# Attention in a one-core language-model tower: value blocks two by two, maxima products dealt by a table, late maxima at step 4

## What was changed

The two `values` blocks of a step now follow each other directly; the products of places 1 and 2 come behind both. `MAX_AT` is written out, with 48 products dealt anew. The products with M move from steps 1 and 2 to steps 0 and 1, the transposes of the keys from 3 and 4 to 2 and 3, and the transposes of the late maxima (heads 8 to 11) from step 0 to step 4; the waits on bank 7 follow the new order. The transposes of the normalised rows stay at steps 5 and 6. The second half of the normalisation on VectorE moves one step behind the first. On the DMA queue the load of the late maxima goes behind `store_h0` and `load_x`.

```diff
-LATE_MAX_AT = 0
-H0_AT = (1, 2)
-KEYS_AT = (3, 4)
+LATE_MAX_AT = 4
+H0_AT = (0, 1)
+KEYS_AT = (2, 3)
 NORM_AT = (5, 6)
...
-MAX_AT = [(1, int(s in VALUES_AT + (LAST_VALUES_AT,)), int(s in VALUES_AT + (LAST_VALUES_AT,)),
-           int(s in H0_AT + PROJECT_AT + OUT_AT), int(s in PROJECT_AT + (PROJECT_AT[2] + 1, SUMS_AT[1] - 2))) for s in range(STEPS)]
+MAX_AT = [(1, 0, 0, 1, 1), (2, 2, 0, 0, 0), (0, 0, 0, 0, 0), (1, 0, 0, 0, 0),
+          (1, 0, 0, 0, 0), (1, 0, 0, 0, 0), (1, 1, 0, 0, 1), (1, 0, 0, 0, 0),
+          (0, 0, 0, 1, 1), (1, 0, 0, 0, 0), (2, 1, 0, 1, 1), (2, 0, 0, 1, 1),
+          (0, 0, 0, 0, 0), (2, 0, 0, 0, 0), (1, 1, 1, 0, 0), (1, 0, 0, 0, 2),
+          (1, 0, 0, 1, 0), (2, 0, 0, 0, 1), (0, 1, 0, 0, 0), (0, 0, 0, 1, 1),
+          (0, 0, 0, 0, 1), (1, 0, 0, 0, 0), (2, 0, 1, 0, 0), (1, 0, 0, 0, 0)]
...
             def sequence(b, par, ahead=True, first=False, front=True, last=False):
-                load_max(b, par, 1)
                 if front:
                     store_h0(b + 2)
                 if ahead:
                     load_x(b + 3)
+                load_max(b, par, 1)
...
                                 normalise(b + 2, 0)
+                            if s == H0_AT[1] + 2 and front:
                                 normalise(b + 2, 1)
...
                             values(b - 1, 1 - par, 5, i)
-                        max_products(1 + i)
-
-
-                    if s == LATE_MAX_AT and main:
-                        if first:
-                            pe.wait_ge(a_m, 2 * b + 1)
-                        else:
-                            pe.wait_ge(v_nm, 3 * b - 1)
-                        max_transpose(b, 1)
+                    for place in (1, 2):
+                        max_products(place)
+
+
                     if s in H0_AT and front:
                         i = H0_AT.index(s)
                         if i == 1:
                             pe.wait_ge(a_h0, 2 * (b + 2) + 1)
+                        elif first and main:
+                            pe.wait_ge(a_m, 2 * b + 1)
                         elif main:
-                            pe.wait_ge(a_m, 2 * b + 2)
+                            pe.wait_ge(v_nm, 3 * b - 1)
                         h0_tiles(b + 2, i, 0)
...
                     if s in NORM_AT and front:
-                        if s == NORM_AT[0]:
+                        if s == NORM_AT[0] and main:
+                            pe.wait_ge(a_m, 2 * b + 2)
+                        elif s == NORM_AT[0]:
                             pe.wait_ge(a_kt, 2 * (b + 1) + 2)
...
+                    if s == LATE_MAX_AT and main:
+                        if not last:
+                            pe.wait_ge(a_kt, 2 * (b + 1) + 2)
+                        else:
+                            pe.wait_ge(v_nm, 3 * b - 1)
+                        max_transpose(b, 1)
...
```

More of the change, by code:

```diff
@@ L1206, in sequence @@
                             pe.wait_ge(a_x, 3 * (b + 2) + 1)
-                        elif not last:
-                            pe.wait_ge(a_kt, 2 * (b + 1) + 2)
                         else:
```

## The program it belongs to

```python
h = tok(x)                                   # token layer: gathered embeddings, Q, V, trace, W_out
h = h + attn(layernorm(h))                   # 16 sentences x 512 tokens, width 192
h = h + ffn(layernorm(h))
# attn
qkv = x @ w_qkv                              # only q and k are used
attn_score  = einsum('binh,bjnh->bijn', q, k) * 192 ** -0.5     # 12 heads of 16
attn_weight = softmax(attn_score, axis=2)
out = einsum('bijn,bjnh->binh', attn_weight, k)                 # the values are the keys
return out.reshape(B, S, W) @ w_out
```

## The kernel as it stood

| what | value |
|---|---|
| time, median of 3 runs | 1281.4 us (1280.87 to 1281.66) |
| the profiled execution: its own time, its span | 1280.39 us, 1278.7 us |
| busy share of the span: TensorE, VectorE, ScalarE, GpSimd | 89%, 71%, 56%, 31% |
| two passes in the middle (613.60 to 718.92 us) | 105.32 us |
| TensorE busy, VectorE busy, ScalarE busy in them | 99.95, 82.48, 67.69 us |
| granted clock of TensorE in them | 1.00 |
| one product for the maxima, its reduction on VectorE | 0.38 us, 0.69 us |
| one exponential on ScalarE (128 x 1024) | 1.02 us |
| TensorE's waits for a reduction (`mx`), 200 to 930 us | 8.7 us in 17 waits |

### Its profile

How to read it: one execution, slowest core, us unless ns; L and a number is a source line. 1 busy time by engine, 2 the same in 40 slices (tenths; PEclk the granted TensorE clock), 3 DMA queues, 4 the chain that set the end, 5 groups by cost and what they waited for, 6 DMA issues and landing times.

```text
span 1278.7 us, 21429 instructions
## 1 busy us (share of the span) xinstructions
PE 1143.1 (89%) x6372; PEld 649.5 (51%) x6372; DVE 902.6 (71%) x2032; ACT 721.9 (56%) x991; POOL 402.5 (31%) x407
## 2 busy tenths in 40 slices
PE   1984679999999999999999999999998879999998
PEld 0883414334444444444444444444432359998898
DVE  4887587787787777877778787787774255666553
ACT  0761306666666666666666666666665655445552
POOL 7754351120120201202012021120201148767774
PEclk8998768999999999999999999999998979999999
DMA  6217450313334143251342314313212022222311
GB/s 186 78 53 233 103 146 26 118 45 125 95 72 122 53 105 103 70 124 53 95 111 62 124 62 86 117 57 113 83 43 82 13 87 75 74 74 79 98 57 37
DMA packets 95424, 113.12 MB, mean 88 GB/s; under 512 B 14289, under 2 KB 82608, under 8 KB 95376
## 3 DMA queue, kind: packets, MB, share of 16 engines
q1 hardware_dynamic: 91408, 103.08, 27.9%
q0 software_dynamic: 3968, 9.44, 2.7%
HBM read 66.07 MB, written 44.04 MB: 86 GB/s over the span
## 4 chain that ended last, share of the span: by engine, by line
PE 43%; issue 32%; DVE 9%; POOL 5%; ACT 2%; DMA 0%; POOLq 0%; DVEq 0%; SPq 0%; ACTq 0%
PE ps L1428 8%; PE ps L1119 7%; PE ps L1438 6%; PE ps L1088 6%; PE ps L1072 4%; PE ps L1106 4%; POOL part L776 3%; PE ps L1440 3%; DVE mx L962 3%; POOL rstd L764 2%; DVE part L958 1%; PE ps L1063 1%; PE ps L636 1%; PE ps L1140 1%; DVE zc L952 1%
## 5 line engine op out<-in xcount | busy, mean ns | idle before, releaser
L962 DVE TENSOR_REDUCE mx<-ps 128x1 f32<-128x512 f32 x768 | 515.8, 689 | 157.6 <-PE ps L1088 152.1
L861 ACT ACTIVATE wide<-ps 128x1024 f32<-128x1024 f32 x384 | 380.3, 1023 | 60.4 <-PE ps L1106 58.8
L1119 PE MATMUL ps<-wide,kaug 128*32 128x512 f32 x1536 | 204.4, 608 | 1.1 <-ACT wide L861 1.1
L1088 PE MATMUL ps<-k_even,q_even 96*128 96x512 bf16 x384 | 154.6, 405 | 11.5 <-DVE mx L962 10.4
L1088 PE MATMUL ps<-wide 96*128 96x512 bf16 x384 | 148.1, 387 | 8.5 <-DVE mx L962 7.1
L764 POOL TENSOR_TENSOR rstd<-ve,half 128x2 f32<-128x2 f32 x32 | 24.8, 776 | 365.1 <-DVE ve L937 365.1
L772 POOL TENSOR_TENSOR rest<-x,part 128x512 f32<-128x512 f32 x48 | 55.7, 1161 | 241.6 <-ACT part L836 241.6
L1327 POOL TENSOR_TENSOR act_lo<-wide,act_hi 128x512 fp32r<-128x512 f32 x96 | 121.9, 1302 | 4.4 <-ACT act_hi L1361 4.4
L1428 PE MATMUL ps<-zc,w0c 128*128 128x512 f32 x480 | 121.2, 405 | 2.0 <-DVE zc L650 2.0
L1358 ACT ACTIVATE wide<-ps,b 128x512 f32<-128x512 f32 x96 | 66.8, 696 | 99.1 <-PE ps L1428 99.1
L1106 PE MATMUL ps<-wide 98*128 98x512 bf16 x384 | 114.4, 381 | 2.9 <-ACT wide L861 2.9
(11 more groups left out here) (149 smaller groups left out, 1599.3 us busy)
## 6 DMA issues: line engine op xcount, KB each, us to landing
parts_d<-part SPq DMA_DIRECT2D x48, 384.0 KB, 2.6
wide<-parts_d SPq DMA_DIRECT2D x288, 64.0 KB, 2.5
q_even<-parts_d SPq DMA_DIRECT2D x144, 64.0 KB, 2.9
k_even<-parts_d SPq DMA_DIRECT2D x144, 64.0 KB, 3.0
h_d<-h SPq DMA_DIRECT2D x16, 384.0 KB, 2.4
y_d<-z_or_y SPq DMA_DIRECT2D x16, 384.0 KB, 2.8
lnxb<-lnx_d SPq DMA_DIRECT2D x15, 383.2 KB, 3.9
lnx_d<-wide POOLq DMA_DIRECT2D x8, 384.0 KB, 11.0
```

Source lines behind the costliest of these rows:

```text
L861: act.activation(E[:, u % 2, s % 4, :, :], ps[:, 2 * (s % 2):2 * (s % 2) + 2, :], ACT.Exp, scale=SCALE).then_inc(a_exp, 1)
L962: dve.tensor_reduce(mx[:, k % NT, k // NT:k // NT + 1], ps[:, 4 + k % 2, :], AX_X, ALU.max, negate=True).then_inc(v_mx, 1)
L1088: pe.matmul(ps[:, 4 + k % 2, :], qs[par][0:ST, h, t * P:(t + 1) * P], ks[par][0:ST, h, :], start=True, stop=True).then_inc(t_mx, 1)
L1119: last = pe.matmul(ps[32 * j:32 * j + 32, 6, :], kaug[par][:, t, 4 * (u // 2) + j, :], E[:, u % 2, j, i, :], start=(t == 0), stop=(t == NT ...
```

## Expected

TensorE was taken to set the pace in the attention, through issue time and a few waits. Joining 17 us, net waits 5 us, less 2 us for bunching gave 20 us, 1261 us; the forecast said 1259 us, range 1243 to 1273 us.

## Timing with the edit

The edit saved 3.5% of the run time.

The kernel after takes 1237.0 us (median of 4 runs, 1235.2 to 1237.6) against 1281.5 us: a ratio of 0.9651, 95% interval 0.9634 to 0.9668.

The account below looks back on a forecast made before the run.

Parts of the forecast that it names:

- The waits that the moved steps remove: TensorE's waits for the late maxima and normalised rows: 9.6 + 13.2 us removed, most of it expected to come back.
- The new waits in the chain through bank 7: Steps 2 to 5, transposes waiting for ScalarE's copies: new waits of 1.3 us a pass, 18 us.
- the net: Waits removed by the moved steps less new waits in the bank 7 chain: 5 us gained.
- The joined blocks, put at 17 us by 0.18 us a step: Joining two value blocks saves about 0.1 us of run-out and 0.08 us, in each of 96 steps: 17 us.
- the bunched products: Products for the maxima closer at steps 1, 11 and 15 to 17, held by the 0.69 us reduction: 2 us more.
- The danger named: Joining saves only 8 us; chain and bunched reductions cost 2.4 us a pass over waits removed: about 1290 us; slower 0.09.

## Looking back

### Why the prediction was right in direction and half as large as the gain

The main cause of the gain is the moved steps: with them alone the kernel took 1250.0 us, 31.4 of the 44.5 us. In its trace passes 0 to 14 are 23.5 us shorter and the last pass 6.3 us; the part behind the attention, which the change does not touch, is 2.7 us shorter too, and the part ahead of it 0.9 us longer. The joined blocks and the new deal of the products together brought the other 13.0 us (1250.0 to 1237.0 us).

- **The waits that the moved steps remove, put at 22.8 us, were mis-sized; this is the step that failed.** The forecast took them from the profile's list of TensorE's waits: 13.2 us in front of the transposes of the normalised rows and 9.6 us in front of those of the late maxima, 1.63 us a pass. Read from start to start, the waits of steps 0 and 2 to 5 were 2.55 us a pass. Where nothing waits, a block of scores, with which a step begins, costs 0.44 us, a product for the maxima 0.22 us, four transposes 0.44 us, a half of the products with M 0.65 us. Without waits steps 0, 3, 4 and 5 of the kernel before are then 1.10 us each and step 2 is 2.18 us; they took 1.93, 1.26, 1.21, 2.24 and 2.49 us, so 0.83 + 0.16 + 0.11 + 1.14 + 0.31 us were waits. The two listed waits, in steps 0 and 5, thus cost 1.97 us and not 1.63 us, and the other three, 0.58 us together, stand in no row of the list. The list counts idle time from the modelled end of a pipelined matmul:

```profile
623.81 0.38 PE L1088 MATMUL ps<-wide 96*128 96x512 bf16 x1
625.12 0.66 PE L1063 MATMUL ps<-ident,z_or_y 128*128 128x128 f32 x4 [0.93 <-DVE z_or_y L946]
625.61 0.60 PE L1106 MATMUL ps<-q_even,k_even 98*128 98x512 bf16 x2
```

The product starts at 623.81 us and lasts 0.38 us, the transposes start at 625.12 us, and 0.93 us is listed; an undisturbed successor would have started 0.22 us after the product, so that wait cost 1.09 us. The Trainium skill, in "Perfetto Trace Analysis", section "Identifying the Most-Contended Engine", says that the busy share of matmuls is no good measure of how close TensorE is to its limit, because pipelined instructions look smaller in the trace. Here busy time misleads too, though the record of this product is longer, not smaller, than what it costs where nothing waits: 0.38 us against 0.22 us.

- **The new waits in the chain through bank 7, put at 1.3 us a pass, were near.** This is the chain of transposes that share one PSUM bank and wait for ScalarE's copies. By the same reading steps 2 to 5 of the kernel with the moved steps alone hold 0.16 + 0.11 + 0.38 + 0.34 = 0.99 us (the list shows 0.3 us of it, 3.3 us in eleven passes); the first two are those of the old steps 3 and 4, moved with the transposes of the keys. In the whole kernel, where step 2 has no product, it is 1.21 us. So the terms removed and new were sized by two different readings, the first too low and the second about whole, and the net came out at 0.33 us a pass. It was 2.55 - 0.99 = 1.56 us with the moved steps alone, and passes 0 to 14 got 23.5 us shorter, where the forecast had 5 us.

- **The last pass was not looked at, and gave 6.3 us.** At its start GpSimd prepares weights of the next layer, and VectorE's subtraction in the split of the maxima took 2.59 us beside it instead of 0.17 us. TensorE idled 4.24 us, and the granted clock was 0.58 in the 4.4 us that followed. The moved steps ask for that result four steps later. With the late maxima moved in the last pass alone the kernel took 1272.5 us instead of 1281.6 us; with GpSimd's work held back by four score blocks instead, 1273.9 us, and the subtraction took 0.17 us. The Trainium skill, in "SBUF — State Buffer", section "Who interferes with whom", says that a VectorE instruction with two SBUF inputs and a GpSimd instruction that reads SBUF share one read interface, and that whichever comes first holds it to its end; the trace agrees: GpSimd's subtraction began 0.07 us ahead of VectorE's, and they ended 0.04 us apart.

- **The joined blocks, put at 17 us by 0.18 us a step, and the bunched products, put at 2 us, were right as a sum: 15 us forecast, 13.0 us measured. Neither size held, and the sum came near by luck.** Joining saves 0.22 to 0.25 us in five of the six steps with value blocks (step 22: 3.29 to 3.04 us) and 0.15 us in step 1, 1.35 us a pass. That would be some 20 us in fifteen passes; the last pass has no products, so its blocks followed each other before too. On top of the moved steps a pass got only 1.01 us shorter, so the products came to stand 0.34 us a pass worse, some 5 us. With the blocks joined alone a pass saved 1.46 us, of which 0.85 us came back, 0.80 us of it in steps 19 and 23, where a third product met the reduction of the first, and the last pass took 2.0 us more at a lower granted clock; the time fell by only 7.5 us. The new deal avoids the loss in steps 19 and 23: on top of joined blocks and moved steps it was worth 9.1 us, while with one product or two back between the blocks of most steps the kernel took 1252.8 us, no better than with the moved steps alone. A value block in 32-column tiles between full-width products changes it twice, and the measured 0.22 us for two changes fewer fits; no run separates the drain from other costs of the change.

- The danger named was that joined blocks save only 0.08 us in a step, 8 us, and that the chain and the bunching eat it. It did not come: a step saved 0.15 to 0.25 us, and the chain's new waits were less than the waits removed. That joined alone brought no more than 7.5 us has another cause, steps 19 and 23 and the last pass. What made the kernel faster were above all the moved steps, which hardly counted in the forecast.

What stays open: the two experiments on the last pass gained 9.1 and 7.7 us in timed runs, against 6.3 and 5.4 us in that pass of their traces. With GpSimd's work held back, 1.8 us of the rest stand in step 1 of the first pass, which that edit does not touch: 3.87 us instead of 5.66 us, at a granted clock of 0.86 instead of 0.50. With the late maxima moved, the profiled execution was the slowest of five (1275.1 us, median 1272.5 us), and no trace shows the rest. No run moves the products with M, the keys, the late maxima or the DMA order by itself in the middle passes; which wait went with which of them is read from the steps of the traces.

### What to carry to other kernels

Where an engine's instructions overlap in its pipeline, take a wait from the starts of neighbouring instructions against an undisturbed pair, and size the waits that a change removes and those that it brings by the same reading. Look at the first and the last pass of a loop apart from the middle: what other engines do there can make one short wait several times as long. When work that spaced out a double-buffered producer is joined, spread the producer's instructions anew in the same change: here joining alone gave 7.5 us on the kernel before and 3.9 us on top of the moved steps, the new spread without joining gave nothing, and the pair gave 13.0 us.

### What the runs showed of the hardware

Not expected: a cast of 16 elements a partition on VectorE took 1.06 us instead of 0.17 us beside a GpSimd cast of 1152 elements a partition, and a subtraction of 16 elements a partition 2.59 us instead of 0.17 us beside a GpSimd subtraction. Both ended within 0.04 us of the GpSimd instruction, and both were back at 0.17 us when that work was held back. One such wait, 4.24 us of idle TensorE, was followed by 4.4 us at a granted clock of 0.58, which cost another 1.8 us in the next step (4.15 us instead of 2.39 us).
